# A graph layer: 17 superblocks sorted instead of 16, rows chosen by digit bits, sums in two weight parts

## The diff under test

Eight superblocks are gathered and 17 sorted. The gathered groups stand in 8 steps of the first phase and in 12 steps of each phase of the loop (before: 15 and 14). The candidate block is chosen in place in PSUM by three predicated copies, one for each bit of the digit, and the result is multiplied by a mask of valid digits. Turned rows are stored list by list, with a list's 32 values side by side. The weights of a sum go in two parts, of columns 0 to 46 and the rest, at partitions 0 and 64 of the result; `acc` and the last matmul's weights follow this layout.

```diff
-GATHERED = 9
-SORTED = 16
+GATHERED = 8
+SORTED = 17
+BITS = 3
+HALF = WIDEST // 2
+CUT = 47
+SECOND = P // 2
+def row_of(f):
+    return f if f < CUT else f - CUT + SECOND
-RP = 7
-FIRST = 2
-PER_STEPS = STEPS - FIRST
+RP = 6
+P_STEPS = [2, 3, 4, 6, 7, 8, 9, 10, 12, 13, 14, 15]
+FIRST_STEPS = [8, 9, 10, 11, 12, 13, 14, 15]
...
-        by_rank = by_rank_raw[:, 0:LISTS * H].bitcast(F16).rearrange("p (i f l) -> p i f l", i=2, f=H)
+        by_rank = by_rank_raw[:, 0:LISTS * H].bitcast(F16).rearrange("p (l i f) -> p l i f", i=2, f=H)
...
         def turned_ranks(i):
-            return turn_bank[i].rearrange("p (f l) -> p f l", l=P)[:, :, 0:C]
+            return turn_bank[i].rearrange("p (f l) -> p l f", l=P)[:, 0:C, :]
...
-                    nc.vector.tensor_tensor(masked[:], rows_of(x, 0, FOLD), masks_of(x, 0, FOLD), ALU.mult).then_inc(masked_low, 1)
-                    nc.vector.copy_predicated(masked[:, :, 0:WIDTH[x] - FOLD, :], masks_of(x, FOLD, WIDTH[x]), rows_of(x, FOLD, WIDTH[x])).then_inc(masked_in, 1)
-                    nc.vector.tensor_tensor(masked[:, :, 0:2, :], masked[:, :, 0:2, :], masked[:, :, 2:4, :], ALU.add).then_inc(folded, 1)
-                    nc.vector.tensor_tensor(found_h[:, x * RANKS:(x + 1) * RANKS, :], masked[:, :, 0, :], masked[:, :, 1, :], ALU.add).then_inc(chosen, 1)
+                    if WIDTH[x] > HALF:
+                        nc.vector.copy_predicated(rows_of(x, 0, WIDTH[x] - HALF), bit_of(x, 2, WIDTH[x] - HALF), rows_of(x, HALF, WIDTH[x])).then_inc(upper_in, 1)
+                    nc.vector.copy_predicated(rows_of(x, 0, 2), bit_of(x, 1, 2), rows_of(x, 2, 4)).then_inc(pair_in, 1)
+                    nc.vector.copy_predicated(rows_of(x, 0, 1), bit_of(x, 0, 1), rows_of(x, 1, 2)).then_inc(one_in, 1)
+                    nc.vector.tensor_tensor(found_h[:, x * RANKS:(x + 1) * RANKS, :], rows_of(x, 0, 1).rearrange("p j b f -> p j (b f)"),
+                                            valid[:, x * RANKS:(x + 1) * RANKS].unsqueeze(2).to_broadcast([C, RANKS, H]), ALU.mult).then_inc(chosen, 1)
...
                     if x >= 2:
-                        if WIDTH[x - 2] == FOLD:
-                            pe.wait_ge(masked_low, ps * (SORTED * STEPS) + u * STEPS + (x - 1))
-                        else:
-                            pe.wait_ge(masked_in, ps * (SORTED * COPIES[STEPS]) + u * COPIES[STEPS] + COPIES[x - 1])
+                        pe.wait_ge(chosen, ps * (SORTED * STEPS) + u * STEPS + (x - 1))
...
-                                                by_rank[:, :, :, g * J + q].rearrange("p i f -> p (i f)"), start=True, stop=True)
+                                                by_rank[:, g * J + q].rearrange("p i f -> p (i f)"), start=True, stop=True)
...
-                parts_p = ((0, 32), (32, 64), (64, 80))
-                parts_s = ((0, 32), (32, 64), (64, 96))
...
-                        for low, high in parts_p:
-                            last = nc.tensor.matmul(seg_p(x)[low:high, :], vals_p[:, slot, j, low:high], sel_p[:, slot_of(x), j, :],
+                        for low, high in ((0, CUT), (CUT, F)):
+                            last = nc.tensor.matmul(seg_p(x)[row_of(low):row_of(high - 1) + 1, :], vals_p[:, slot, j, low:high], sel_p[:, slot, j, :],
                                                     start=(j == 0), stop=(j == J - 1))
...
-                        for low, high in parts_s:
-                            last = nc.tensor.matmul(seg_s(g)[low:high, :], vals_s[:, g % RS, j, low:high], sel_s[:, g % RS, j, :],
+                        for low, high in ((0, CUT), (CUT, FS)):
+                            last = nc.tensor.matmul(seg_s(g)[row_of(low):row_of(high - 1) + 1, :], vals_s[:, g % RS, j, low:high], sel_s[:, g % RS, j, :],
                                                     start=(j == 0), stop=(j == J - 1))
```

More of the change, by code:

```diff
@@ L39 @@
 WIDEST = 8
-COPIES = [sum(w > WIDEST // 2 for w in WIDTH[:x]) for x in range(STEPS + 1)]
-FOLD = WIDEST // 2
+BITS = 3
+HALF = WIDEST // 2
+UPPERS = [sum(w > HALF for w in WIDTH[:x]) for x in range(STEPS + 1)]
 SHIFT = 2 * NA
@@ L75, with slot_of, first_in @@
 assert PER_STEPS % RP == 0
-def slot_of(x):
-    return (x - FIRST + 1) % RP
+def slot_of(q):
+    return (q - PER_FIRST) % RP
+def first_in(slot):
+    return [q for q in range(RP) if slot_of(q) == slot][0]
 def step_of(g):
@@ L86, in place_p @@
 def place_p(x):
-    return x - FIRST + sum(len(SUMS[y]) for y in range(x))
+    return P_STEPS.index(x) + sum(len(SUMS[y]) for y in range(x))
 def place_s(g, last):
-    return (0 if last else max(0, step_of(g) - FIRST + 1)) + g
+    return (0 if last else sum(y <= step_of(g) for y in P_STEPS)) + g
 def bass_gnn_preln(
@@ L117, in bass_gnn_preln @@
     assert E == C * CHUNK and TILES == (GATHERED + SORTED) * LISTS and N == C * NP
-    assert N <= NPAD <= N + WINDOW and NQ == SORTED * PER_STEPS + 1
+    assert N <= NPAD <= N + WINDOW and NQ == (SORTED - 1) * PER_STEPS + PER_FIRST
     h_ext = nc.dram_tensor("h_ext", (2 * NPAD, H), F32, kind="Internal").ap()
@@ L287, in bass_gnn_preln @@
         hot_in = sem("hot_in")
-        mask_in = sem("mask_in")
+        bits_in = sem("bits_in")
         found_in = sem("found_in")
-        masked_low = sem("masked_low")
-        masked_in = sem("masked_in")
-        folded = sem("folded")
+        upper_in = sem("upper_in")
+        pair_in = sem("pair_in")
+        one_in = sem("one_in")
         chosen = sem("chosen")
@@ L447, in _ @@
                         low_ahead(0, step, 1)
-                    if step >= FIRST - 1:
-                        sums_p(step - 1, step)
+                    if step in FIRST_STEPS:
+                        q = FIRST_STEPS.index(step)
+                        sums_p(q, slot_of(q))
                 with sp.Fori(0, SORTED - 1) as t:
@@ L502, in _ @@
                 nc.gpsimd.memset(back_row[:, x * RANKS:(x + 1) * RANKS], float(BACK[x]))
+            for k in range(BITS):
+                nc.gpsimd.memset(bit_no[:, k:k + 1], 1 << k)
             nc.gpsimd.memset(turn[:], 0.0)
@@ L559, in _ @@
             act.wait_ge(turned, FIRST_W + 1)
-            nc.scalar.copy(w_cols[:, 0:H], turn_bank[FIRST_W % 4][0:FS, 0:H]).then_inc(placed, 1)
+            nc.scalar.copy(w_cols[:, 0:H], turn_bank[FIRST_W % 4][0:row_of(FS), 0:H]).then_inc(placed, 1)
             for i, (k, m) in enumerate(rank_parts):
@@ L593, in weigh, with rel_of_p @@
                     return last
-                def rel_of_p(q, x):
-                    nc.scalar.copy(rel_p[:, slot_of(x)], rel_t[:, bass.ds(q * J, J)].unsqueeze(2).to_broadcast([P, J, 2])).then_inc(rel_p_in, 1)
+                def rel_of_p(q, slot):
+                    nc.scalar.copy(rel_p[:, slot], rel_t[:, bass.ds(q * J, J)].unsqueeze(2).to_broadcast([P, J, 2])).then_inc(rel_p_in, 1)
                 def rel_of_s(u, g):
@@ L617, in round_ranks @@
                         act.wait_ge(ranks_turned, ps * (TURNED * SORTED) + u * TURNED + i + 1)
-                        nc.scalar.copy(by_rank[:, 0, i * PART_F:(i + 1) * PART_F, :], turned_ranks(i)).then_inc(rank_top, 1)
+                        nc.scalar.copy(by_rank[:, :, 0, i * PART_F:(i + 1) * PART_F], turned_ranks(i)).then_inc(rank_top, 1)
                 act.wait_ge(pass_open, ps + 1)
-                rel_of_p(0, FIRST - 1)
-                rel_of_p(1, FIRST)
-                sel_of_p(0, FIRST - 1)
                 for step in range(STEPS):
-                    if step + 3 < STEPS:
-                        rel_of_p(step + 2, step + 3)
-                    else:
+                    if step + 3 in FIRST_STEPS:
+                        q = FIRST_STEPS.index(step + 3)
+                        rel_of_p(q, slot_of(q))
+                    if step + 3 >= STEPS:
                         for g in SUMS[step + 3 - STEPS]:
                             rel_of_s(0, g)
-                    if step + 2 < STEPS:
-                        sel_of_p(step + 1, step + 2)
+                    if step + 2 in FIRST_STEPS:
+                        q = FIRST_STEPS.index(step + 2)
+                        sel_of_p(q, slot_of(q))
                 round_ranks(0)
@@ L637, in _ @@
                                 place_h(t, g)
[L638 to L641, removed]
+                        for x in ([2, 3] if step == 0 else [step + 3]):
+                            if x in P_STEPS:
+                                q = PER_FIRST + P_STEPS.index(x)
+                                rel_of_p(t * PER_STEPS + q, slot_of(q))
                         for g in SUMS[(step + 3) % STEPS]:
@@ L682, in _ @@
             dve.sem_inc(pass_open, 1)
+            for i in range(2):
+                nc.vector.memset(seg[i][:], 0.0).then_inc(seg_zero, 1)
             dve.wait_ge(x_in, 16)
@@ L755, in _ @@
             nc.vector.tensor_copy(own[:], own_i[:])
-            nc.vector.tensor_scalar(digit[:], iota[:, 0:WIDEST], float(ZERO), None, ALU.add)
```

(58 more changed lines are left out.)

148 lines of the change are left out of this document (75 added, 73 removed).

## The computation

```python
h = jnp.maximum(_layernorm(x, axis=-1), 0.0)      # x: 12500 x 16
h = h @ W_node.T
rf = review_feat @ W_review.T                     # edge_attr: 400000 x 64, W_review: 16 x 64
m = (h[src_idx] + rf) * edge_w                    # 400000 edges, dst sorted
rst = jax.ops.segment_sum(m, dst_idx, num_segments=N_NODES)
return x + rst
```

## Where the time went without the edit

| | us |
|---|---|
| three runs | 2960.8, 2965.02, 2979.51 |
| median | 2965.02 |
| the profiled execution: its own time | 2966.92 |
| its span in the trace | 2964.8 |
| TensorE matmuls busy | 2011.1 (68%) |
| VectorE busy | 1471.6 (50%) |
| ScalarE busy | 982.2 (33%) |
| GpSimd busy | 1176.7 (40%) |
| mean granted TensorE clock | 0.785 of full speed |

### Profiler output for the unedited kernel

One profiled execution on the slowest core, in us unless ns is written; L12 is line 12 of the kernel. 1 busy time (PEld: TensorE's weight loads), 2 busy tenths in 40 slices (PEclk: granted clock), 3 DMA queues, 4 the chain that ended last, 5 costly groups with the idle time before them and its releaser, 6 DMA issues.

```text
span 2964.8 us, 100737 instructions
## 1 busy us (share of the span) xinstructions
PE 2011.1 (68%) x37540; PEld 1760.8 (59%) x37540; DVE 1471.6 (50%) x3393; ACT 982.2 (33%) x4245; POOL 1176.7 (40%) x1177
## 2 busy tenths in 40 slices
PE   1277776767677676767767677776767667677685
PEld 0266666656566565656656566665666566666574
DVE  8845445444444444435444444544445444444566
ACT  1212324333242333324333232333324333232345
POOL 1755443434444343443434334343443434344320
PEclk8587777878777787878877777777777877777796
DMA  4222222222222222222222222222222222222234
GB/s 115 52 59 53 66 66 63 66 60 71 65 69 62 60 66 67 68 66 67 71 60 64 67 59 66 64 68 61 64 72 63 70 60 62 67 62 66 63 98 68
DMA packets 514010, 196.93 MB, mean 66 GB/s; under 512 B 475071, under 2 KB 496196, under 8 KB 513212
## 3 DMA queue, kind: packets, MB, share of 16 engines
q1 hardware_dynamic: 474853, 178.88, 23.9%
q0 software_dynamic: 36000, 9.29, 3.1%
q10 hardware_dynamic: 2609, 1.55, 0.3%
HBM read 186.67 MB, written 2.92 MB: 64 GB/s over the span
## 4 chain that ended last, share of the span: by engine, by line
PE 52%; issue 26%; DVE 10%; another core or an unknown queue 6%; ACT 2%; DVEq 2%; DMA 1%; ACTq 0%; SPq 0%
PE found L1110 34%; PE seg L1149 9%; PE seg L1139 6%; PE edge_h L1124 3%; DVE big L770 2%; ACT mid L592 1%; DVE perm L860 1%; DVE masked L824 1%; DVEq L875 1%; DVE by_rank L888 1%; DVE by_rank L715 1%; DVE by_rank L714 1%; DMA big<-in_src_dram 1%; DVE big L715 1%
## 5 line engine op out<-in xcount | busy, mean ns | idle before, releaser
L530 POOL DMA_INDIRECT vals_p<-h_ext,idx_t x1125 | 1158.2, 1029 | 1611.6 <-PE seg L1139 1322.4
L1110 PE MATMUL found<-table,big 128*128 128x112 f16 (+2 forms) x16384 | 1263.3, 242 | 646.5 <-issue 515.9
L1110 PEld LDWEIGHTS found<-table,big 128*128 128x128 f16 x16384 | 1073.5, 114 | 814.5 <-issue 690.4
L592 ACT ACTIVATE sel_p<-hit_p,wgt_t 128x64 f32<-128x64 f16 x1125 | 292.7, 335 | 1146.1 <-DVE hit_p L845 596.9
L592 ACT ACTIVATE mid<-mid,wgt_t 128x64 f32<-128x64 f16 x2000 | 499.8, 333 | 64.6 <-DVE mid L845 62.7
L824 DVE TENSOR_TENSOR masked<-found,mask 125x512 f32<-125x512 f32 x256 | 176.3, 689 | 561.0 <-PE found L1110 394.4
L1149 PE MATMUL seg<-mid 128*32 128x64 f32 x12000 | 367.0, 254 | 82.8 <-issue 53.6
L871 DVE SCALAR_TENSOR_TENSOR acc<-seg,count_p,acc 80x64 f32 x225 | 62.9, 279 | 675.6 <-issue 675.2
L1149 PEld LDWEIGHTS seg<-mid 128*32 128x32 f32 x12000 | 327.0, 135 | 100.2 <-issue 74.7
L770 DVE TENSOR_SCALAR big<-low_all,own 128x2004 f16<-128x2004 f16 x516 | 356.3, 733 | 2.6 <-DMA low_all<-low_dram 2.6
L1139 PE MATMUL seg<-sel_p,vals_p 128*32 128x64 f32 (+1 forms) x6750 | 261.5, 268 | 69.4 <-issue 69.2
(11 more groups left out here) (131 smaller groups left out, 552.5 us busy)
## 6 DMA issues: line engine op xcount, KB each, us to landing
low_all<-low_dram SPq DMA_DIRECT2D x128, 501.0 KB
mid<-in_edge_attr_dram SPq DMA_DIRECT2D x400, 160.0 KB
vals_p<-in_edge_attr_dram SPq DMA_DIRECT2D x232, 160.0 KB
vals_p<-h_ext,idx_t POOLq DMA_INDIRECT x1125
big<-in_dst_dram SPq DMA_DIRECT2D x1, 1562.5 KB
big<-in_edge_weight_dram SPq DMA_DIRECT2D x1, 1562.5 KB
h_ext<-mid SPq DMA_DIRECT2D x2, 781.2 KB
low_all<-low_dram ACTq DMA_DIRECT2D x2, 501.0 KB
```

Source lines behind the costliest of these rows:

```text
L530: pool.indirect_dma_start(vals_p[:, q % RP, j, R:F], None, h_ext, bass.IndirectOffsetOnAxis(ap=idx_t[:, q * J + j:q * J + j + 1], axis=0), ...
L592: last = nc.scalar.activation(sel[:, j, :], hit[:, j, :], ACT.Copy, scale=wgt_t[:, bass.ds(tile + j, 1)])
L1110: last = nc.tensor.matmul(found[x % 2][:, r * P:r * P + n], hot[:, x // 2 % 2, a, col:col + P], rows, start=(a == 0 and part == 0), stop=( ...
```

## A guess before measuring

The prediction took TensorE's work to set the time. Its terms, 111 + 7 + 11 + 4 - 210, gave -77 us against 2965 us; leaning a little lower for fewer instructions, it forecast 2875 us, with 2790 to 2970.

## On the chip

New time over old: 0.9522, so faster.

The changed kernel takes 2830.49 us (median of 10 runs, 2819.96 to 2840.47); the kernel before, run beside it, 2975.62 us (2946.04 to 2997.0). The ratio is 0.9522, with a 95% interval of 0.9488 to 0.9556: 4.8% faster. The profiled execution took 2833.2 us, with a span of 2831.4 us in the trace.

The account below looks back on a forecast made before the run.

Parts of the forecast that it names:

- the 17th superblock: TensorE: a sixteenth more look-ups with issue 111 us, waits 7, reordering 11, longer sort about 4; 133 us of cost.
- the sums: TensorE's sums: two weight parts for three drop a third of the records, 250 us of 751, taken as 210 us gain.
- The reordering: TensorE's reordering matmuls, 170.5 us for 16 superblocks: 11 us more for the 17th, nothing counted for the contiguous operand.
- the new choosing of rows: VectorE's choosing of rows: shorter, but VectorE waits most for TensorE's look-ups, so it should buy little.
- the fewer gathers: Gathered groups: fewer of them should buy little, since TensorE's work sets the time.
- The wait for the split ranks: TensorE's wait, 103.7 us over 14 times, comes once more with another sorted superblock: 7 us of cost.
- The 4 us for a longer sort: The sort with another superblock: about 4 us of cost, an estimate without a profile row.
- The rival that the prediction named: Sums: wider parts take half again as long, only issue falls, by 41 us; about 3057 us; slower by over 1%: 0.16.
- The lean to a lower time: TensorE's issue gaps follow the instruction count, which falls by about a seventh; the forecast leans a little lower, to 2875 us.

## Looking back

### Why the prediction came out right in sum, and its steps did not

The prediction gave 2875 us (2790 to 2970), faster; measured were 2830.49. The direction and the range held, and TensorE still sets the time: the chain of waits that ended last lies 55% on its work and 24% on its issue time, in which it waits for nothing that the profile shows. But of the terms that the prediction added up only the smallest came near, so that the sum came out right is luck. It had the 17th superblock at 133 us of cost, where it was worth 57 us, and the sums at 210 us of gain, where they were worth 46: these two misses, 190 and 164 us, nearly cancel. The reordering (72 us of gain) and the new choosing of rows (101 us of cost), both put at almost nothing, partly cancel too.

**The main cause.** TensorE is paced by the gathering more than by the number of look-ups. In both kernels nearly all of TensorE's issue gaps fall 2 to 8 us after GpSimd starts the five indirect DMAs of a gathered group, here called a burst: of the time before matmuls that start 0.4 to 1.5 us after the one before them, 799 of 822 us in the kernel before and 739 of 743 us in the changed one (300 to 2700 us of the traces). In the changed kernel a step beside a burst takes about 11 us, and a step without one about 6. With the gathers taken out, and all matmuls left in, the kernel took 1703.12 us instead of 2830.49. The change gathers 200 groups instead of 225 and leaves TensorE less to do in each step: contiguous rows for the reordering and fewer records in the sums. A phase of the loop fell from 177.5 to 159.3 us and the first phase from 135.5 to 95.2: over 15 loop phases and the first about 313 us, an estimate from these lengths, which more than pays for the 159 us of one phase more. That is the gain, and a slower way to choose the rows gives part of it back. In the profile's totals TensorE's matmuls are 89 us less busy, 66 us of it in the reordering, and TensorE is 45 us less idle. Undone one at a time in the changed kernel, the parts were worth:

| undone alone | us | against 2830.49 |
|---|---|---|
| rows turned list by list | 2902.15 | +72 |
| 17 superblocks sorted, in their steps | 2887.19 | +57 |
| sums in two parts | 2876.34 | +46 |
| rows chosen in place by bits | 2729.7 | -101 |

They sum to 74 us, about half of the 145 us of the whole change, so some of the gain appears only with the parts together, or comes from what was not undone alone. That remainder is not settled. The times come in part from different chips; by the ratios to the kernel before, each taken on one chip, the four are 64, 46, 36 and -83 us.

**The price of the 17th superblock: 111 us of look-ups and issue, 7 of waits, 11 of reordering and 4 of sorting, with the fewer gathers buying little.** This failed in its largest part. With 16 sorted in the changed kernel, the time rose by 57 us. The prediction spread issue time over the look-ups before which it stood, but it belongs to the gathers: with 125 more indirect DMAs and 1024 fewer look-ups, the issue time before the look-ups was 697.6 us for 607.2. The wait for the split ranks, which was to grow by 7 us, fell from 103.7 to 64.1 us. The 4 us for a longer sort, for which there was no row, came near: the first look-up starts at 146.8 us for 140.5, 6 us later.

**A third of the sums' records as a third of their 751 us, taken as 210 us.** Mis-sized. Going back to three parts cost 46 us. The sums were as long busy with two parts as with three (0.92 us a sorted group in both kernels); nearly all of their issue time, 122.8 us, went, but 91 us more stood before the look-ups. The rival that the prediction named, that a part of 47 or 49 columns takes half again as long as one of 32, described the sums' busy time rightly. That the kernel was still not slower lies in the other terms. The lean to a lower time, for fewer instructions, had the right sign: with one part instead of two the kernel took 2728.26 us.

The Trainium skill's page "TensorEngine Tiling (Array Packing)", section "Key Properties", says that different tiles of the array can load weights and multiply in parallel. The trace agrees: three parts side by side take as long as two, 0.92 us, while one part of 96 columns took 1.32 us.

**The reordering adds 11 us, and its contiguous operand counts for nothing more.** Wrong: the matmuls fell from 170.5/2000 = 85 ns to 104.5/2125 = 49 ns each, and storing the rows the old way cost 72 us, as much as these matmuls' busy time rose. The rows to see it in were at hand: 85 ns busy for 32 columns, more than the 77 ns of a look-up of up to 128 columns (1263.3/16384). The Trainium skill's page "SBUF — State Buffer", section "Door 1: The DMA port swizzle", says that each access which moves to a new 16-byte line pays for it. The trace agrees, with 34 to 36 ns a matmul for values 250 bytes apart.

**The shorter choosing should buy little.** It cost. With the rows chosen as before, through masks into SBUF, the changed kernel took 2729.7 us. It is not the longer hold on the PSUM bank: with the masks, and TensorE waiting as late as in the changed kernel, it was 2725.96 us. The writing to PSUM does not explain most of it either: with the choosing by bits done in SBUF, at one more copy a step, it was 2804.96 us, and what that copy costs is not separated. VectorE was less busy in the slower kernel (1417.3 us for 1553.1), so its busy time says nothing of this price. By what means the choosing by bits slows TensorE stays open.

### What to carry to other kernels

Where the chain of waits that ended last shows a quarter of "issue", do not spread it over the instructions before which it stands: sort the gaps by what the other engines do at that moment, here a burst of indirect DMAs, and price the work by the step beside a burst (about 11 us here) and the step without (about 6). Compare a matmul's busy time with its columns; one that takes longer than a wider one, here 85 ns for 32 columns and 77 ns for up to 128, may have a slow operand. When several parts change at once, an end time that fits says little of the terms: undoing each alone showed here one part that cost 101 us inside a change that won 145.

### What the runs showed of the hardware that was not expected

- While a burst of five indirect DMAs of 128 rows runs, TensorE issues at full pace for about 3 us and then mostly one to five matmuls each 0.7 or 1.4 us. The last late matmul, one that starts 0.4 to 1.5 us after the one before it, comes 7.2 to 7.4 us after the burst's start (medians of the kernels with gathers). Without gathers the same matmuls ran in 1703.12 us instead of 2830.49. How GpSimd's bursts slow TensorE's issue is not shown; the DMAs' issuing and their traffic went out together.
- It is not the fetching of instruction blocks as such: 286 packets on the instruction queue, of about 1.1 us each, in the kernel with gathers and in that without. The Trainium skill's page "Runtime: NRT & Kernel Launch", section "Instruction fetch mechanics", calls the cost of crossing a block boundary mostly hidden; the kernel without gathers agrees, with only 77.9 us of idle time before 17408 look-ups, 5.4 us of it issue.
- One weight part instead of two made each sorted sum longer (1.32 us for 0.92) and the kernel 102 us faster (2728.26 us): fewer instructions were worth more here than shorter sums.
- Two kernels with the same code on TensorE took 2830.49 and 2725.96 us because VectorE chose rows in different ways; the granted clock was 0.798 to 0.809 in the runs of the first and 0.816 to 0.822 in those of the second. By what means is not shown.
